# Loading the second x tile ahead of the key weights, and multiplying the first two tiles side by side

## The chip, the cores and the metric

The kernel runs as one program on the 8 cores of one Trainium2 chip. Each core has a matrix engine (TensorE, PE in the profile), VectorE (DVE), ScalarE (ACT), GpSimd (POOL) and SyncE (SP), which here issues all loads and stores; PEld is TensorE loading weights. The metric is the device time in microseconds (us) of the slowest core. Of the kernel before, three runs gave 367.18, 367.49 and 367.85 us; the median is 367.49 us.

## The reference, cut to what matters

Sixteen sequences of 1024 tokens with 512 channels go through one layer: a linear attention with 16 heads and then a feed-forward part, each with a residual and a layer norm behind it. Only the first lines matter here:

```python
qkv = x @ Wqkv.T + bqkv
q, k, v = jnp.split(qkv, 3, axis=-1)
q = rmsnorm(q, gq)
k = rmsnorm(k, gk)
...
q = apply_rope(q, cos, sin)
k = apply_rope(k, cos, sin)
qf = jax.nn.relu(q)
kf = jax.nn.relu(k)
```

What follows (sums of keys and values over a sequence, the output projection, the mixing with the token before, the gate) is left as it is by the change.

## The kernel before, in words

Each core takes two sequences, 2048 tokens, as 16 tiles of 128 tokens. x comes transposed (`x_T`), so that a tile is 128 partitions by 4 chunks of 128 tokens, 256 KB. The three weight matrices for keys (WK), queries (WQ) and values (WV) come in 4 chunks of 128x512 each, 256 KB a chunk, from `w_kqv`.

Every number goes to TensorE as a high part and a low part. ScalarE copies a loaded block into the high part (`x_high`, L622, for a tile of x; `w_high`, L627, for a chunk of weights), and VectorE subtracts that from the block to get the low part (`x_low`, L946; `w_low`, L937). TensorE then needs three matmuls for each chunk: high by high (L400), high by low (L402), low by high (L403). So a product of one tile with one weight matrix is 4 chunks times 3 matmuls, 12 matmuls of 128x512, summed in one bank of PSUM. Before the product the bias is put into the bank: for tiles 0 and 1 of the keys by two small matmuls (`bias_begins`, L391), for the others by a copy on ScalarE (`q_bias`, `v_bias`, L639), which counts up `a_pq` or `a_pv`.

The order of work is written out by hand, one list for each engine; semaphores connect the lists. All loads of the first 40 us go through SP's one queue in the order in which SP's list issues them.

- **SP** loads a row of bias, x tile 0, the four key chunks, x tile 1, the first query chunk, the query bias, the other query chunks, the value chunks, the value bias and so on (L327 to L345).
- **ScalarE** follows that order (L801 to L820): `x_high(0)`, `w_high(WK)`, `x_high(1)`, then the squares of the keys of tile 0 (`k_squares(0)`, L635) between the key and the query chunks, and the two query biases between query chunks.
- **VectorE** likewise (L1114 to L1120).
- **TensorE** (L530 to L548) first runs matmuls on ones into banks that nobody reads (L532, L535), begins the key banks with the bias row (L391), runs two more matmuls on ones (L541) and then does `k_product(0)`, `k_product(1)`, `q_product(0)`, `q_product(1)`, `v_product(0)`, `v_product(1)`. In a product of tile 0 each chunk waits for the low part of its weights (`d_w`), and `k_product(1)` waits for the low part of x tile 1 (`d_x`, 2). The names `psum_k`, `psum_q`, `psum_v` and, for the value product of tile 0, `psum_o` in the profile tell the products apart.

After that the loop over 16 steps goes on (three products, the key-value sum, and later the attention output of an earlier tile in each), then the feed-forward part.

Of the kernel before, what the change touches and what calls it, by code (L numbers as in the profile page):

```python
# [41 lines left out]
def need(eng, sem, count):  # L42

    if count > 0:
        eng.wait_ge(sem, count)


def f32(ap):
    return ap.bitcast(F32)


def postnorm_layer(nc, x, x_T, w_kqv, b_kqv, g_kq, w_out, b_out, g_out, w_ffn, mu_rk,
# [3 lines left out]
    KC = D // P  # L56
# [27 lines left out]
    def sb(name, shape, dt=F32):  # L84
        return ctx.enter_context(nc.sbuf_tensor(name, shape, dt))

    def sem(name):
        return ctx.enter_context(nc.semaphore(name))

    def bank(name):  # L90
        return ctx.enter_context(nc.psum_tensor(name, [P, D], F32))
# [18 lines left out]
    with ctx:  # L110
# [6 lines left out]
        WK, WQ, WV = range(3)  # L117
        wa_hi = sb("wa_hi", [P, 3, KC, D], F32R)
        wa_lo = sb("wa_lo", [P, 3, KC, D], F32R)
# [18 lines left out]
        xT_hi = cut([P, 2, KC, P], F32R)  # L138
        xT_lo = cut([P, 2, KC, P], F32R)
# [65 lines left out]
        psum_q = [bank("psum_q0"), bank("psum_q1")]  # L205
        psum_k = [bank("psum_k0"), bank("psum_k1")]
# [19 lines left out]
        a_w, d_w = [sem(f"a_w{w}") for w in range(3)], [sem(f"d_w{w}") for w in range(3)]  # L226
# [3 lines left out]
        a_x, d_x = sem("a_x"), sem("d_x")  # L230
        t_q, t_k, t_v, t_kv = sem("t_q"), sem("t_k"), sem("t_v"), sem("t_kv")
        a_pq, a_pk, a_pv, a_po = sem("a_pq"), sem("a_pk"), sem("a_pv"), sem("a_po")
# [53 lines left out]
        def _(sp):  # L286
            def load_x(s):
                if s >= 2:
                    sp.wait_ge(d_x, s - 1)
                sp.dma_start(xT_in[:, s % 2], x_T[s]).then_inc(x_loaded[s % 2], 16)  # L290

            def load_w(w, chunks=range(KC)):
                for c in chunks:
                    sp.dma_start(w_stage[w][c], w_kqv[c * P:(c + 1) * P, w * D:(w + 1) * D]) \
                        .then_inc(w_in[w][c], 16)
# [30 lines left out]

            sp.dma_start(bias_row, b_kqv[0:1, WK]).then_inc(row_in, 16)  # L327
            load_x(0)
            load_w(WK)
            load_x(1)  # L330
            load_w(WQ, [0])
            load_bias(WQ)
            load_w(WQ, [1, 2, 3])
# [53 lines left out]
        def _(pe):  # L387
# [6 lines left out]
            def product(psum, lhs_hi, lhs_lo, rhs_hi, rhs_lo, ready=None, onto=False):  # L394


                for c in range(KC):
                    if ready:
                        pe.wait_ge(*ready(c))
                    nc.tensor.matmul(psum, lhs_hi(c), rhs_hi(c), start=(c == 0 and not onto), stop=False,  # L400
                                     skip_group_check=onto)
                    nc.tensor.matmul(psum, lhs_hi(c), rhs_lo(c), start=False, stop=False, skip_group_check=onto)  # L402
                    last = nc.tensor.matmul(psum, lhs_lo(c), rhs_hi(c), start=False, stop=(c == KC - 1),  # L403
                                            skip_group_check=onto)
                return last

            def x_product(psum, s, w):
                return product(psum[:, :], lambda c: xT_hi[:, s % 2, c], lambda c: xT_lo[:, s % 2, c],
                               lambda c: wa_hi[:, w, c], lambda c: wa_lo[:, w, c],
                               (lambda c: (d_w[w], c + 1)) if s == 0 else None, onto=True)  # L410

            def q_product(s):
                pe.wait_ge(a_pq, s + 1)
                x_product(psum_q[s % 2], s, WQ).then_inc(t_q, 1)

            def k_product(s):
                pe.wait_ge(d_x, s + 1)
                need(pe, a_pk, s - 1)
                x_product(psum_k[s % 2], s, WK).then_inc(t_k, 1)

            def v_product(s):
                pe.wait_ge(a_pv, s + 1)
                x_product(v_bank[s], s, WV).then_inc(t_v, 1)
# [107 lines left out]
            for psum in (*psum_q, psum_o, psum_v):  # L531
                last = nc.tensor.matmul(psum[:, :], ones_r[:, 0:P], ones_r[:, :], start=True, stop=True)  # L532
# [7 lines left out]
            for _ in range(2):  # L540
                nc.tensor.matmul(psum_t[:, :], ones_r[:, 0:P], ones_r[:, :], start=True, stop=True)  # L541

            k_product(0)
            k_product(1)
            q_product(0)
            q_product(1)
            v_product(0)
            v_product(1)  # L548
            for s in range(2, MIX_START):
# [68 lines left out]
        def _(act):  # L618
            def x_high(s):
                act.wait_ge(x_loaded[s % 2], 16 * (s // 2) + 16)  # L620
                need(act, t_v, s - 1)
                nc.scalar.activation(xT_hi[:, s % 2], xT_in[:, s % 2], ACT.Copy).then_inc(a_x, 1)  # L622

            def w_high(w, chunks=range(KC)):
                for c in chunks:
                    act.wait_ge(w_in[w][c], 16)
                    nc.scalar.activation(wa_hi[:, w, c], w_stage[w][c], ACT.Copy).then_inc(a_w[w], 1)  # L627
# [5 lines left out]
            def square_sum(src, n, which, done):  # L633

                nc.scalar.activation(squares[:, :], src, ACT.Square,  # L635
                                     accum_out=sum_sq[:, n, which:which + 1]).then_inc(done, 1)

            def bias_ahead(psum, bias, done):
                nc.scalar.activation(psum, bias, ACT.Copy).then_inc(done, 1)  # L639
# [10 lines left out]
            def q_bias(s):  # L650
                if s == 0:
                    act.wait_ge(t_begun, 1)
                    act.wait_ge(bias_in[WQ], 16)
                need(act, d_qp, s - 1)
                if s == TB + 2:
                    act.wait_ge(d_n, KC)
                bias_ahead(psum_q[s % 2][:, :], bias_kqv[:, WQ], a_pq)
# [22 lines left out]
            def k_squares(s):  # L680
                act.wait_ge(t_k, s + 1)
                need(act, a_sq, s)
                need(act, a_so, s - ATTN_LAG)
                square_sum(psum_k[s % 2][:, :], s, SK, a_sk)
# [120 lines left out]
            act.wait_ge(row_in, 16)  # L805
            nc.scalar.activation(row_hi[0:1], bias_row, ACT.Copy).then_inc(a_row, 1)
            x_high(0)
            w_high(WK)
            x_high(1)
            k_squares(0)  # L810
            w_high(WQ, [0])
            q_bias(0)
            w_high(WQ, [1, 2, 3])
            q_bias(1)
            w_high(WV)
            v_bias(0)
            v_bias(1)
# [115 lines left out]
        def _(dve):  # L933
            def w_low(w):
                for c in range(KC):
                    dve.wait_ge(a_w[w], c + 1)
                    nc.vector.tensor_tensor(wa_lo[:, w, c], w_stage[w][c], f32(wa_hi[:, w, c]),  # L937
                                            ALU.subtract).then_inc(d_w[w], 1)
# [5 lines left out]
            def x_low(s):  # L944
                dve.wait_ge(a_x, s + 1)
                nc.vector.tensor_tensor(xT_lo[:, s % 2], xT_in[:, s % 2], f32(xT_hi[:, s % 2]), ALU.subtract) \  # L946
                    .then_inc(d_x, 1)
# [166 lines left out]
            dve.wait_ge(a_row, 1)  # L1114
            nc.vector.tensor_tensor(row_lo[0:1], bias_row, f32(row_hi[0:1]), ALU.subtract).then_inc(d_row, 1)
            x_low(0)
            w_low(WK)
            x_low(1)
            w_low(WQ)
            w_low(WV)  # L1120
            k_gain(0)
# [345 lines left out]
```

## Time and profile before

| | |
|---|---|
| median of 3 runs | 367.49 us (367.18 to 367.85) |
| the profiled execution | 369.85 us |
| its span on the slowest core, core 4 | 368.1 us |
| spans of all 8 cores | 364.9 to 368.1 us |
| PE busy on core 4 | 348.2 us (95%) |
| DVE, ACT, POOL busy on core 4 | 270.6, 226.7, 191.5 us |
| bytes moved on core 4 | 30.84 MB, mean 84 GB/s |

The profiled execution took 369.85 us, and the span of its slowest core, from its first to its last instruction, is 368.1 us, so 1.75 us lie around the span. The profile shows one execution. Each of its rows in the timeline gives a start, a length, engine, line, operation, what is written and read, and in brackets the idle time of the engine ahead of it with what ended that. Matmuls overlap, so a matmul's length is longer than its distance from the next one.

### The profile page before, as it was taken

How to read it: one execution, taken by the hardware profiler on the slowest of the kernel's cores; microseconds unless marked ns; L12 is line 12 of the kernel's file. 1: busy time of each engine (PE TensorE's matmuls, PEld its weight loads, DVE VectorE, ACT ScalarE, POOL GpSimd, SP SyncE). 2: the span in 40 equal slices, each digit the busy share in tenths (PEclk: the TensorE clock that was granted, in tenths of full speed). 3: DMA queues.
4: the chain of work that ended last, by engine and by line, in shares of the span. 5: the costliest groups of instructions: out<-in, count | busy, mean ns of one | idle time of the engine just before them, and what ended most of it. 6: DMA issues, size and time to landing. Idle time of an engine off the chain costs nothing.

```text
span 368.1 us, 6460 instructions; the slowest of 8 cores (364.9 to 368.1 us)
## 1 busy us (share of the span) xinstructions
PE 348.2 (95%) x2167; PEld 282.8 (77%) x2167; DVE 270.6 (74%) x455; ACT 226.7 (62%) x462; POOL 191.5 (52%) x295
## 2 busy tenths in 40 slices
PE   8999999999999999998899998998988998899993
PEld 5787888887677888886688886976966987797973
DVE  3668655555898988885898896897897849583844
ACT  5766656558555656653878475565656767566651
POOL 2036644444346655757462384474573685626353
PEclk9999999999999999999899999999999999999998
DMA  6995001112111121049205241331421434251011
GB/s 181 318 307 167 30 31 29 36 31 68 40 30 47 49 78 59 28 82 230 64 17 98 60 104 65 68 107 59 86 87 59 84 88 106 67 112 44 19 57 57
DMA packets 54947, 30.84 MB, mean 84 GB/s; under 512 B 35585, under 2 KB 44417, under 8 KB 54914
## 3 DMA queue, kind: packets, MB, share of 16 engines
q1 hardware_dynamic: 54914, 30.43, 30.9%
q8 instruction: 17, 0.28, 0.3%
q14 instruction: 16, 0.13, 0.1%
HBM read 22.03 MB, written 8.39 MB: 83 GB/s over the span
## 4 chain that ended last, share of the span: by engine, by line
PE 44%; DVE 20%; POOL 11%; issue 10%; ACT 7%; DMA 4%; SPq 3%; DVEq 0%; ACTq 0%; POOLq 0%
DVE area L1065 4%; PE psum_k L400 4%; PE psum_k L403 4%; PE psum_k L402 4%; PE psum_v L400 4%; PE psum_q L400 4%; PE psum_q L402 3%; PE psum_q L403 3%; PE psum_v L402 3%; PE psum_v L403 3%; POOL inv_std L1303 3%; PE psum_o L400 2%; DVE q_prod L997 2%; DVE stats L1033 2%; PE psum_o L403 2%
## 5 line engine op out<-in xcount | busy, mean ns | idle before, releaser
L1243 POOL TENSOR_TENSOR area<-area 128x256 f32<-128x256 f32 x32 | 24.1, 775 | 49.6 <-DVE area L967 49.6
L1300 POOL TENSOR_SCALAR var_eps<-mean_var 128x1 f32<-128x1 f32 x32 | 10.3, 321 | 62.5 <-DVE mean_var L1035 60.0
L400 PE MATMUL psum_q<-wa_hi,key_hi 128*128 128x256 f32 x128 | 36.6, 286 | 1.0 <-DVE wa_lo L1072 1.0
L400 PE MATMUL psum_v<-wa_hi,area_r 128*128 128x512 f32 (+1 forms) x92 | 36.9, 401 | 0.0
L402 PE MATMUL psum_q<-wa_lo,key_hi 128*128 128x256 f32 x128 | 36.2, 283 | 0.0
L403 PE MATMUL psum_q<-wa_hi,key_lo 128*128 128x256 f32 x128 | 36.2, 283 | 0.0
L402 PE MATMUL psum_v<-wa_lo,area_r 128*128 128x512 f32 (+1 forms) x92 | 35.5, 386 | 0.0
L403 PE MATMUL psum_v<-wa_hi,area_r 128*128 128x512 f32 (+1 forms) x92 | 35.4, 385 | 0.0
L1065 DVE SCALAR_TENSOR_TENSOR area<-area,mu 128x256 f32<-128x256 f32 x64 | 30.6, 535 | 4.5 <-ACT area L756 4.5
L788 ACT ACTIVATE y<-h_sum,shift,inv_std 128x512 f32<-128x512 f32 x16 | 13.1, 819 | 31.0 <-POOL shift L1308 31.0
L768 ACT ACTIVATE wa_hi<-area 128x512 fp32r<-128x512 f32 x32 | 19.6, 625 | 20.1 <-DVE area L1065 20.1
L1243 POOL TENSOR_TENSOR q_ring<-area 128x256 f32<-128x256 f32 x32 | 23.8, 766 | 13.8 <-DVE area L967 13.8
L1335 POOL TENSOR_TENSOR area<-area,y 128x512 f32<-128x512 f32 x15 | 22.7, 1515 | 14.3 <-DVE area L1084 14.3
L1295 POOL TENSOR_TENSOR h_sum<-h_sum,x_res 128x512 f32<-128x512 f32 x16 | 22.5, 1404 | 14.6 <-DVE h_sum L1028 14.6
L400 PE MATMUL psum_o<-fold_hi,qT_hi 128*128 128x512 f32 x64 | 26.7, 418 | 3.4 <-ACT psum_o L639 3.2
L400 PE MATMUL psum_k<-wa_hi 128*128 128x512 f32 x64 | 25.6, 399 | 3.3 <-POOL wa_lo L1341 3.3
L1077 DVE TENSOR_TENSOR area_r<-area,area_r 128x512 fp32r<-128x512 f32 x16 | 17.2, 1073 | 12.6 <-ACT area L779 12.6
L400 PE MATMUL psum_k<-wa_hi,area_r 128*128 128x512 f32 x64 | 25.5, 398 | 0.6 <-DVE wa_lo L937 0.5
L403 PE MATMUL psum_o<-fold_hi,qT_lo 128*128 128x512 f32 x64 | 25.6, 401 | 0.0
L400 PEld LDWEIGHTS psum_q<-wa_hi,key_hi 128*128 128x128 f32 x128 | 24.5, 191 | 1.5 <-issue 1.4
L402 PE MATMUL psum_o<-fold_lo,qT_hi 128*128 128x512 f32 x64 | 25.5, 399 | 0.0
L400 PE MATMUL psum_q<-wa_hi,area_r 128*128 128x512 f32 x64 | 25.4, 397 | 0.0
(184 smaller groups left out, 1072.0 us busy)
## 6 DMA issues: line engine op xcount, KB each, us to landing
area<-x_T SPq DMA_DIRECT2D x16, 256.0 KB, 2.7
x_res<-x SPq DMA_DIRECT2D x16, 256.0 KB, 2.8
y_mid<-y_blocks SPq DMA_DIRECT2D x64, 64.0 KB
area<-y_mid SPq DMA_DIRECT2D x64, 64.0 KB, 2.7
out<-area SPq DMA_DIRECT2D x15, 256.0 KB, 2.0
y<-w_kqv SPq DMA_DIRECT2D x8, 256.0 KB, 6.4
y<-w_ffn SPq DMA_DIRECT2D x6, 256.0 KB, 9.1
q_ring<-w_kqv SPq DMA_DIRECT2D x4, 256.0 KB, 8.3
```

The costliest lines, as they stand in the source:

```text
L400: nc.tensor.matmul(psum, lhs_hi(c), rhs_hi(c), start=(c == 0 and not onto), stop=False, skip_group_check=onto)
L402: nc.tensor.matmul(psum, lhs_hi(c), rhs_lo(c), start=False, stop=False, skip_group_check=onto)
L403: last = nc.tensor.matmul(psum, lhs_lo(c), rhs_hi(c), start=False, stop=(c == KC - 1), skip_group_check=onto)
L768: nc.scalar.activation(hi[:, c:c + 2], mix[:, c:c + 2], ACT.Copy).then_inc(a_m, 1)
L788: nc.scalar.activation(dst, src, ACT.Identity, bias=shift[:, place, n:n + 1], scale=inv_std[:, place, n:n + 1]).then_inc(done, 1)
L1065: nc.vector.scalar_tensor_tensor(out=mix, in0=y_part, scalar=mu[:, 1 - i // KC, c:c + 1], in1=rest, op0=ALU.mult, op1=ALU.add).then_inc(d_ ...
L1077: nc.vector.tensor_tensor(uT_lo[:, 2 * i:2 * i + 2], act_u[:, i], f32(uT_hi[:, 2 * i:2 * i + 2]), ALU.subtract).then_inc(d_ul, 1)
L1243: last = nc.gpsimd.tensor_tensor(parts[0][:, :, side], parts[1][:, :, side], parts[2][:, :, 1 - side], ALU.add)
L1295: nc.gpsimd.tensor_tensor(h_sum[:, n % 2, :], h_sum[:, n % 2, :], x_res[:, n % 2, :], ALU.add) \
L1300: nc.gpsimd.tensor_scalar(var_eps[:, place, n:n + 1], mean_var[:, place, n, 1:2], LN_EPS, None, ALU.add).then_inc(eps_added, 1)
L1303: nc.gpsimd.tensor_tensor(inv_std[:, place, n:n + 1], var_eps[:, place, n:n + 1], half[:, 1:2], ALU.pow).then_inc(inverted, 1)
L1335: nc.gpsimd.tensor_tensor(z[:, t % 2, :], z[:, t % 2, :], y[:, t % Y_RING, :], ALU.add).then_inc(p_z, 1)
```

## The change

SP issues the load of x tile 1 right behind that of tile 0, ahead of the four key chunks. ScalarE and VectorE split x tile 1 before the key chunks. TensorE multiplies tiles 0 and 1 together: for each chunk of the key weights the three matmuls of tile 0 and then the three of tile 1, and the same for the queries. It waits for both tiles' x (`d_x`, 2) ahead of the keys and for both query biases (`a_pq`, 2) ahead of the queries. On ScalarE the two query biases stand together behind the first query chunk, and `k_squares(0)` goes behind the last query chunk. The value products stay as they were.

```diff
             load_x(0)
+            load_x(1)
             load_w(WK)
-            load_x(1)
             load_w(WQ, [0])
...
-                               (lambda c: (d_w[w], c + 1)) if s == 0 else None, onto=True)
+                               (lambda c: (d_w[w], c + 1)) if s == 0 and w == WV else None, onto=True)
+
+            def first_products(psum_pair, w, done):
+
+                for c in range(KC):
+                    pe.wait_ge(d_w[w], c + 1)
+                    for s in (0, 1):
+                        for lhs, rhs in ((xT_hi, wa_hi), (xT_hi, wa_lo), (xT_lo, wa_hi)):
+                            last = nc.tensor.matmul(psum_pair[s][:, :], lhs[:, s, c], rhs[:, w, c], start=False,
+                                                    stop=(c == KC - 1 and lhs is xT_lo), skip_group_check=True)
+                        if c == KC - 1:
+                            last.then_inc(done, 1)
...
-            k_product(0)
-            k_product(1)
-            q_product(0)
-            q_product(1)
+            pe.wait_ge(d_x, 2)
+            first_products(psum_k, WK, t_k)
+            pe.wait_ge(a_pq, 2)
+            first_products(psum_q, WQ, t_q)
             v_product(0)
             v_product(1)
...
             x_high(0)
+            x_high(1)
             w_high(WK)
-            x_high(1)
-            k_squares(0)
             w_high(WQ, [0])
             q_bias(0)
+            q_bias(1)
             w_high(WQ, [1, 2, 3])
-            q_bias(1)
+            k_squares(0)
             w_high(WV)
...
             x_low(0)
+            x_low(1)
             w_low(WK)
-            x_low(1)
             w_low(WQ)
```

On TensorE, behind the last two matmuls on ones, the list before reads as follows (`psum_k0` and `psum_k1` are the key banks of tiles 0 and 1, `d_w0` counts the low parts of the key chunks, `d_x` those of x):

```order
L541 MATMUL psum_t<-ones_r 128x512 x2
L400 MATMUL psum_k0<-wa_hi,area_r 128x512 [waits d_w0,d_x]
L402 MATMUL psum_k0<-wa_lo,area_r 128x512
L403 MATMUL psum_k0<-wa_hi,area_r 128x512
L400 MATMUL psum_k0<-wa_hi,area_r 128x512 [waits d_w0]
L402 MATMUL psum_k0<-wa_lo,area_r 128x512
L403 MATMUL psum_k0<-wa_hi,area_r 128x512
```

and so on for four chunks, and `psum_k1` follows with 12 matmuls behind one wait for `d_x`. The same place in the change:

```order
L552 MATMUL psum_t<-ones_r 128x512 x2
L418 MATMUL psum_k0<-wa_hi,area_r 128x512 [waits d_w0,d_x]
L418 MATMUL psum_k0<-wa_lo,area_r 128x512
L418 MATMUL psum_k0<-wa_hi,area_r 128x512
L418 MATMUL psum_k1<-wa_hi,area_r 128x512
L418 MATMUL psum_k1<-wa_lo,area_r 128x512
L418 MATMUL psum_k1<-wa_hi,area_r 128x512
L418 MATMUL psum_k0<-wa_hi,area_r 128x512 [waits d_w0]
```

Each wait for a key chunk now has six matmuls behind it, where it had three.

On ScalarE the list before, from the first x tile to the value bias (`wa_hi` the high parts of weights, `area_r` those of x; the value bias of tile 0 goes to `psum_o`):

```order
L622 ACTIVATE area_r<-area 128x512
L627 ACTIVATE wa_hi<-y 128x512 x4
L622 ACTIVATE area_r<-area 128x512
L635 ACTIVATE squares,sum_sq<-psum_k0 128x512
L627 ACTIVATE wa_hi<-y 128x512
L639 ACTIVATE psum_q0<-area 128x512
L627 ACTIVATE wa_hi<-y 128x512 x3
L639 ACTIVATE psum_q1<-area 128x512
L627 ACTIVATE wa_hi<-q_ring 128x512 x4
L639 ACTIVATE psum_o<-area 128x512
```

and in the change:

```order
L633 ACTIVATE area_r<-area 128x512 x2
L638 ACTIVATE wa_hi<-y 128x512 x5
L650 ACTIVATE psum_q0<-area 128x512
L650 ACTIVATE psum_q1<-area 128x512
L638 ACTIVATE wa_hi<-y 128x512 x3
L646 ACTIVATE squares,sum_sq<-psum_k0 128x512
L638 ACTIVATE wa_hi<-q_ring 128x512 x4
L650 ACTIVATE psum_o<-area 128x512
```

The split of x tile 1 moved ahead of the key chunks, the two query biases stand together, and the squares of tile 0's keys come behind the query chunks.

## Rows read from the trace of the kernel before

**Rows 1.** Spans and clock: each core's span and mean granted TensorE clock.

```profile
core 1: 365.8 us, clock 0.995
...
core 3: 365.3 us, clock 0.998
core 4: 368.1 us, clock 0.990
```

**Rows 2.** Busy time by stretch, core 4: stretch, length, PE, PEld, DVE, ACT, POOL, granted clock, DMA share, GB/s.

```profile
14.10:19.50 5.40, 5.40 (x25) 4.49 (x24) 4.32 (x8) 4.62 (x10) 0.00 (x0) 1.00 1.03 298
...
25.20:60.00 34.80, 34.80 (x301) 27.63 (x300) 24.50 (x38) 21.42 (x45) 19.91 (x30) 1.00 0.30 93
60.00:100.00 40.00, 40.00 (x290) 30.60 (x289) 24.18 (x38) 24.68 (x55) 16.68 (x26) 1.00 0.14 40
```

**Rows 3.** Timeline of core 4, 6 to 15 us.

```profile
6.60 0.64 PE L541 MATMUL psum_t<-ones_r 128*128 128x512 f32 x2
6.69 0.63 ACT L627 ACTIVATE wa_hi<-y 128x512 fp32r<-128x512 f32 x1 [1.20 <-DMA y<-w_kqv]
...
8.10 0.50 PE L400 MATMUL psum_k<-wa_hi,area_r 128*128 128x512 f32 x1 [0.16 <-DVE wa_lo L937]
...
10.04 0.63 ACT L622 ACTIVATE area_r<-area 128x512 fp32r<-128x512 f32 x1 [0.44 <-DMA area<-x_T]
...
11.45 0.50 PE L400 MATMUL psum_k<-wa_hi,area_r 128*128 128x512 f32 x1
...
12.49 0.59 ACT L639 ACTIVATE psum_q<-area 128x512 f32<-128x512 f32 x1
...
14.31 0.39 PE L400 MATMUL psum_q<-wa_hi,area_r 128*128 128x512 f32 x1
```

**Rows 4.** Timeline of core 1, 4 to 21 us.

```profile
4.98 0.63 ACT L627 ACTIVATE wa_hi<-y 128x512 fp32r<-128x512 f32 x1 [0.52 <-DMA y<-w_kqv]
...
7.07 0.71 PE L541 MATMUL psum_t<-ones_r 128*128 128x512 f32 x2
8.21 1.21 ACT L627 ACTIVATE wa_hi<-y 128x512 fp32r<-128x512 f32 x2 [2.60 <-DMA y<-w_kqv]
...
9.62 0.51 PE L400 MATMUL psum_k<-wa_hi,area_r 128*128 128x512 f32 x1 [1.15 <-DVE wa_lo L937]
...
10.63 0.63 ACT L622 ACTIVATE area_r<-area 128x512 fp32r<-128x512 f32 x1
...
15.00 0.39 PE L400 MATMUL psum_q<-wa_hi,area_r 128*128 128x512 f32 x1
...
19.18 0.60 ACT L639 ACTIVATE psum_o<-area 128x512 f32<-128x512 f32 x1 [0.82 <-DMA area<-b_kqv]
...
20.49 0.39 PE L400 MATMUL psum_o<-wa_hi,area_r 128*128 128x512 f32 x1
```

**Rows 5.** Timeline of core 3, 6 to 18 us.

```profile
6.24 0.62 PE L541 MATMUL psum_t<-ones_r 128*128 128x512 f32 x2
...
9.17 0.50 PE L400 MATMUL psum_k<-wa_hi,area_r 128*128 128x512 f32 x1 [1.62 <-DVE wa_lo L937]
9.51 0.40 PE L402 MATMUL psum_k<-wa_lo,area_r 128*128 128x512 f32 x1
...
14.40 0.39 PE L400 MATMUL psum_q<-wa_hi,area_r 128*128 128x512 f32 x1
...
17.76 0.60 ACT L639 ACTIVATE psum_o<-area 128x512 f32<-128x512 f32 x1
```

**Rows 6.** Timeline of core 4 at 175 us.

```profile
175.65 0.46 PE L435 MATMUL psum_kv<-area 128*32 128x33 f32 x32 [1.98 <-ACT area L705]
```

**Rows 7.** Busy time by stretch of core 4 around that, columns as in Rows 2.

```profile
175.00:177.00 2.00, 1.35 (x36) 1.12 (x37) 1.76 (x3) 2.00 (x5) 1.16 (x2) 0.92 0.41 116
177.00:179.00 2.00, 2.00 (x6) 1.63 (x5) 1.97 (x4) 1.92 (x9) 0.71 (x2) 0.50 0.50 167
179.00:181.00 2.00, 2.00 (x10) 1.59 (x9) 1.51 (x4) 0.69 (x3) 0.00 (x0) 0.73 0.01 2
```

## The prediction

> **What bounds the kernel now.** I read the spans of the cores first. Cores 1 and 3 need 365.8 and 365.3 us; core 4 is the slowest with 368.1 us at the lowest mean clock [rows 1]. Then I read the busy time by stretch: on core 4 TensorE is busy without a gap from 14.10 us to 19.50 us, from 25.20 to 60.00 and from 60.00 to 100.00 [rows 2]. So for a long time after the start every tenth of a microsecond by which the query products start earlier or later should reach the end. The spans bear this out. Core 1 starts the queries at 15.00 us [rows 4] and core 3 at 14.40 us [rows 5]; span less start is 350.8 us on the one and 350.9 us on the other. What differs between these two cores is nearly all in the start. I therefore forecast the start of the query products on each core and add it to the span.
>
> The timelines of the start show what sets it. A load lands, ScalarE makes the high part, VectorE the low part, then TensorE may multiply. From ScalarE's start to the product this takes 6.69 to 8.10 us on core 4 [rows 3] and 8.21 to 9.62 us on core 1 [rows 4], 1.41 us on both. The key products of tile 0 stop between chunks (1.15 us of idle time on core 1 [rows 4], 1.62 us on core 3 [rows 5]). The products of tile 1 start only when its own x has come, at 11.45 us on core 4 [rows 3].
>
> **The loads.** The load of x tile 1 has the size of a chunk, 256 KB, and passes four of them in SP's one queue. Nothing else in the queue moves. I take it that a landing depends on the place in the queue: x tile 1 then lands where the first key chunk did, each key chunk where the next one did, and the last key chunk where x tile 1 did. The first key product can start 1.41 us after ScalarE takes the third load, which is when the second chunk's product started before: 8.10 us on core 4, 9.62 on core 1, 9.17 on core 3 [rows 3 to 5].
>
> **The products.** There are 24 key matmuls and 24 query matmuls before and after; none is added. The 24 query matmuls on core 1 take from 15.00 to 20.49 us, 5.49 us [rows 4]. The first matmul after a wait is followed at 0.34 us (9.17 to 9.51 us [rows 5]) instead of 5.49 / 24 = 0.23 us, so 24 of them behind one wait need 5.49 + 0.11 = 5.60 us. Six matmuls behind each chunk take about 1.4 us. The last key chunk is ready 1.41 us after the old place of x tile 1, at 10.04 + 1.41 = 11.45 us on core 4 and 10.63 + 1.41 = 12.04 us on core 1, ahead of its turn (8.10 + 0.11 + 18 x 0.23 = 12.3 us and 13.9 us). So on these cores only the first chunk is waited for. The queries then start
>
> - on core 4 at 8.10 + 5.60 = 13.70 us, where it was 14.31 us [rows 3]: 0.61 us gained;
> - on core 1 at 9.62 + 5.60 = 15.22 us, where it was 15.00 us [rows 4]: 0.22 us lost;
> - on core 3 at 9.17 + 5.60 = 14.77 us, where it was 14.40 us [rows 5]: 0.37 us lost.
>
> The gain comes where the third load lands early. Where it lands late, the change gives up three matmuls that filled a wait anyway, and the time in which x tile 1 was awaited is too short to pay for that: on core 1 the last of the six loads is taken 10.63 - 8.21 = 2.42 us after the third, while 12 matmuls take 2.75 us.
>
> **The edits on ScalarE and the other waits.** The wait for both query biases costs nothing: on core 4 the first was copied at 12.49 us [rows 3] behind the squares of tile 0's keys, which now come later. Even from there two copies of 0.59 us end at 13.67 us, ahead of 13.70. If that cover went, the queries would wait by as much as the copies are late. The squares of tile 0's keys move behind the query chunks; the value chunks queue behind them. ScalarE is idle for 0.82 us ahead of the value bias on core 1 [rows 4], about what the squares take there, and on core 3 the bias is copied at 17.76 us [rows 5], 2 us ahead of need. So I cost this at nothing too; without this cover the value products would wait for it. VectorE's order only follows. Query chunks are needed half as often as before and load in the same places.
>
> **The sum.** Core 1 is the slowest core without the disturbance that core 4 shows, and stays it: 365.8 + 0.22 = 366.0 us; core 3 comes to 365.3 + 0.37 = 365.7 us. The profiled execution of 369.85 us has 1.75 us around core 4's span. With core 1 in its place it would be 365.8 + 1.75 = 367.55 us, which agrees with the median of 367.49 us. So the disturbance of core 4 is not in the median, and the forecast is 367.49 + 0.22 = **367.7 us**. A measurement of this kernel can tell about 0.2% from no change, 0.73 us; the forecast is no change. Its own range is 367.2 to 368.2 us: the three cores change by -0.61 to +0.37 us, and landings differ from run to run.
>
> **Rival 1, slower: the clock falls in the new wait.** Today the first key product needs only the second load, the first chunk, which core 1 takes at 4.98 us [rows 4], so it follows the matmuls on ones closely; afterwards TensorE waits from their end to the third load's product. That is 6.86 to 9.17 us on core 3, 2.31 us [rows 5], 7.78 to 9.62 us on core 1, 1.84 us [rows 4], and 7.24 to 8.10 us, 0.86 us, on core 4 [rows 3]. The trace has a wait of this length: core 4 idled 1.98 us ahead of its key-value sums at 175.65 us [rows 6], and soon after the granted clock was 0.50, that is 1.2 instead of 2.4 GHz [rows 7]. For the rival speaks that length. Against it speaks that waits of 1.62 us on core 3 and 1.15 us on core 1 in the same start left the clock full [rows 4, 5]. The new waits lie on both sides of the one that cost it. The price: the low clock lasted 0.32 us of the first stretch, 2.00 of the second and 1.08 of the third, 3.4 us [rows 7]. If TensorE multiplies all that time, half of it is lost, 1.7 us; if the first microsecond still lies in the wait, 1.2 us. On core 3 that gives 365.7 + 1.2 to 1.7 = 366.9 to 367.4 us, on core 1 367.2 to 367.7 us, against 365.8 us now: 1.1 to 1.9 us more, so **368.6 to 369.4 us**. One core in most runs is enough, since the slowest counts. The point from which it decides lies between the longest wait that held, 1.62 us, and the one that did not, 1.98 us.
>
> The Trainium skill, "TensorE: Matmul & The Clock Gate", section "Why this matters for your kernels", advises to keep idle gaps between bursts of matmuls under some 3 us to avoid a drop. By that rule none of the new waits would cost the clock, and the sum stays at the forecast. Here the row differs: a wait of 1.98 us was followed by the fall.
>
> **Rival 2, earlier landings.** The 2.60 us that ScalarE idles ahead of the third load on core 1 [rows 4] may belong to the weight chunks or to that execution and not to the place in the queue. Then the key products start earlier, the wait is short and the clock stays. The gain is limited by the value bias: its load keeps its place, and on core 1 its copy ends at 19.18 + 0.60 = 19.78 us, while the value products start at 20.49 us today [rows 4]. That leaves at most 0.71 us: 366.8 us, just inside no change. Where the value bias also lands earlier, as on core 3 (copied at 17.76 us [rows 5]), it could be a little more. For it speaks core 4, where the idle time ahead of the same load was 1.20 us [rows 3]; against it that two of the three cores had the long one.
>
> **How the numbers follow.** The forecast gets 0.45, rival 1 0.43, rival 2 0.12. Of rival 2 I put 0.07 beyond 0.2%, which is the chance of faster; slower is rival 1 with 0.43; the rest, 0.50, is no change. The range of 366.8 to 369.4 us reaches from rival 2's limit to the dear end of rival 1, since both signs beyond the forecast are needed to hold eight in ten.
>
> **What would show it.** In the changed profile, x tile 1's high part should stand right behind that of tile 0, and the first matmul of line 418 1.41 us after ScalarE takes the first key chunk, with 24 key matmuls behind it in about 5.6 us. Span less start of the queries should again be 350.8 to 350.9 us on undisturbed cores. Rival 1 would show as a granted clock of 0.50 between 7 and 13 us on some cores and key matmuls 0.43 us apart. Rival 2 would show as a first key chunk taken before 7 us on all cores, and a value product that waits for the value bias. The prediction is wrong if span less start changes, if chunks behind the first are waited for on the slowest core, or if a query or value product waits for a bias.

## The result, and the profile after

The changed kernel took 388.18, 388.48, 387.46 and 387.72 us, median 387.95 us; the kernel before, run beside it on the same chip, 367.63 us in the median. The ratio is 1.056 (95% interval 1.054 to 1.058): 20 us slower. The forecast was 367.7 us in a range of 366.8 to 369.4 us. The ratio compares executions in which cores ran at a lowered clock with executions of the kernel before in which none did.

The profiled execution took 388.18 us. Its spans and mean granted clocks (four of the eight cores; the others lie between 385.6 and 386.1 us):

```profile
core 1: 385.6 us, clock 0.919
...
core 3: 386.1 us, clock 0.916
core 4: 385.3 us, clock 0.921
...
core 7: 386.4 us, clock 0.917
```

In [rows 1] cores 1 and 3 stood at 0.995 and 0.998. Now every core is 17 to 21 us longer at a mean clock 0.07 to 0.08 lower. No single core is late, so one core's landings cannot be the cause. In the execution of 387.46 us, of which there is no trace, only cores 4 and 5 were long (385.2 and 385.6 us, clock 0.918 and 0.919); the other six took 364.5 to 367.2 us. The busy time by stretch of core 4 tells when the clock was low (columns as in [rows 2]):

```profile
4.00:16.00 12.00, 10.48 (x44) 8.26 (x43) 7.31 (x12) 8.46 (x16) 0.00 (x0) 1.00 0.99 279
16.00:18.00 2.00, 2.00 (x10) 1.64 (x9) 1.87 (x3) 1.47 (x3) 0.00 (x0) 0.93 1.01 314
25.20:60.00 34.80, 34.80 (x253) 27.90 (x252) 21.68 (x34) 18.71 (x38) 17.19 (x26) 0.81 0.26 85
60.00:100.00 40.00, 40.00 (x272) 32.24 (x271) 19.28 (x29) 21.90 (x50) 15.04 (x25) 0.81 0.11 34
100.00:170.00 70.00, 70.00 (x418) 55.38 (x418) 53.37 (x91) 37.11 (x77) 32.80 (x53) 0.81 0.15 42
170.00:180.00 10.00, 10.00 (x74) 8.18 (x73) 6.41 (x12) 5.24 (x13) 3.63 (x7) 0.89 0.32 73
180.00:300.00 120.00, 113.38 (x645) 91.78 (x644) 101.11 (x174) 76.97 (x158) 72.03 (x106) 1.00 0.36 87
```

In the stretches at 0.81 TensorE is busy without a gap, as in [rows 2], so its busy share tells nothing; the counts do. From 25.2 to 60 us it issues 253 matmuls where it issued 301, from 60 to 100 us 272 where it issued 290. Beside the counts stands a granted clock of 0.81 of 2.4 GHz, neither of the two levels that the trace of before had (1.00 and 0.50). It begins between 13.5 and 17.4 us, on both cores of a pair (0 and 1, 2 and 3, and so on) within 0.3 us, and ends between 176 and 178 us on all of them.

The timeline of core 1, the core of [rows 4], at the start:

```profile
7.07 0.85 PE L552 MATMUL psum_t<-ones_r 128*128 128x512 f32 x2
7.23 1.33 ACT L638 ACTIVATE wa_hi<-y 128x512 fp32r<-128x512 f32 x2 [1.12 <-DMA y<-w_kqv]
...
8.73 0.47 PE L418 MATMUL psum_k<-wa_hi,area_r 128*128 128x512 f32 x1 [0.81 <-DVE wa_lo L948]
...
11.94 1.12 ACT L650 ACTIVATE psum_q<-area 128x512 f32<-128x512 f32 x2 [0.90 <-DMA area<-b_kqv]
...
14.29 0.39 PE L418 MATMUL psum_q<-wa_hi,area_r 128*128 128x512 f32 x1
...
18.15 0.60 ACT L650 ACTIVATE psum_o<-area 128x512 f32<-128x512 f32 x1 [0.37 <-DMA area<-b_kqv]
...
20.18 0.43 PE L400 MATMUL psum_o<-wa_hi,area_r 128*128 128x512 f32 x1
20.44 0.43 PE L402 MATMUL psum_o<-wa_lo,area_r 128*128 128x512 f32 x1
...
23.33 0.43 PE L400 MATMUL psum_v<-wa_hi,area_r 128*128 128x512 f32 x1
...
179.26 0.50 PE L400 MATMUL psum_v<-wa_hi,area_r 128*128 128x512 f32 x1
```

In the kernel before, the value product of tile 0 starts at 20.49 us on this core [rows 4], and the last two of these matmuls stand there as:

```profile
23.21 0.39 PE L400 MATMUL psum_v<-wa_hi,area_r 128*128 128x512 f32 x1
...
159.45 0.50 PE L400 MATMUL psum_v<-wa_hi,area_r 128*128 128x512 f32 x1
```

The start itself went well: the first query product stands at 14.29 us, where it stood at 15.00 us [rows 4]. What follows is stretched: the 12 matmuls of tile 0's value product, from 20.18 to 23.33 us, are 3.15 / 12 = 0.2625 us apart, where the same 12 took 2.72 us before, 0.227 us apart. From the first of them to the late value product of the last line it is 179.26 - 20.18 = 159.08 us, and 159.45 - 20.49 = 138.96 us before: 20.1 us more for the same matmuls. From there to the end of the span it is 385.6 - 179.26 = 206.3 us in the change and 365.8 - 159.45 = 206.4 us before. So the whole loss lies between the start and 179 us. The query matmuls themselves, in which the clock fell, take 20.18 - 14.29 = 5.89 us instead of 5.49 us.

### The profile page after: what moved, and what is told of

It reads as the page before. It is cut to its first block, busy times and chain, and to the rows that moved or that the text cites. A ratio compares the mean times of both kernels' runs of the same rounds, so it can differ in the third digit from the quotient of the medians.

```text
span 386.4 us, 6460 instructions; the slowest of 8 cores (385.3 to 386.4 us)
## 1 busy us (share of the span) xinstructions
PE 367.4 (95%) x2167; PEld 300.2 (78%) x2167; DVE 269.4 (70%) x455; ACT 227.2 (59%) x462; POOL 189.3 (49%) x295
## 4 chain that ended last, share of the span: by engine, by line
PE 51%; DVE 19%; POOL 11%; issue 9%; ACT 6%; DMA 1%; DVEq 0%; SPq 0%; POOLq 0%; ACTq 0%
PE psum_v L400 4%; PE psum_k L400 4%; PE psum_k L402 4%; PE psum_k L403 4%; DVE area L1076 4%; PE psum_v L403 4%; PE psum_v L402 4%; PE psum_q L400 4%; PE psum_q L403 4%; PE psum_q L402 4%; POOL inv_std L1314 3%; DVE q_prod L1008 2%; DVE stats L1044 2%; PE psum_o L403 2%; PE psum_o L402 2%
## 5 line engine op out<-in xcount | busy, mean ns | idle before, releaser
L1311 POOL TENSOR_SCALAR var_eps<-mean_var 128x1 f32<-128x1 f32 x32 | 10.7, 335 | 65.5 <-DVE mean_var L1046 63.0
L400 PE MATMUL psum_v<-wa_hi,area_r 128*128 128x512 f32 (+1 forms) x92 | 39.2, 426 | 0.0
L403 PE MATMUL psum_v<-wa_hi,area_r 128*128 128x512 f32 (+1 forms) x92 | 37.7, 409 | 0.0
L402 PE MATMUL psum_v<-wa_lo,area_r 128*128 128x512 f32 (+1 forms) x92 | 37.6, 409 | 0.0
L1039 DVE SCALAR_TENSOR_TENSOR h_sum<-psum_o,rms,gain_o 128x512 f32<-128x512 f32 x16 | 12.0, 750 | 20.1 <-POOL rms L1300 20.1
L767 ACT ACTIVATE area<-area,mu_rest 128x256 f32<-128x256 f32 x56 | 24.5, 498 | 1.6 <-DMA area<-y_mid 1.6
```

The source lines that it names most:

```text
L767: nc.scalar.activation((mix_k, mix_r)[i // KC][:, c], yT[:, b % 2, c, 0:BLK], ACT.Copy, scale=mu_rest[:, 1 - i // KC, c:c + 1]).then_inc(a ...
L1039: nc.vector.scalar_tensor_tensor(out=h_sum[:, n % 2, :], in0=psum_o[:, :], scalar=rms[:, n, SO:SO + 1], in1=gain_o[:, :], op0=ALU.mult, op ...
```

## The experiments

My theory after the result was that the way in which the unbroken run of matmuls on data begins makes the clock fall to 0.81; its rivals were that the order side by side does it by itself, that the earlier loads do, and later that it depends only on how soon after the program's start the run begins. A matmul on ones multiplies a tile filled with 1.0 into a bank that nobody reads; a matmul on data multiplies x or weights. In what follows "a fall" is a clock of 0.81 on at least one pair of cores; in every execution without one all pairs stayed at a mean clock above 0.98. The kernel before had a fall in 5 of its 39 executions (one pair to three, 387 to 400 us), so a single execution decides nothing, and how often it fell is counted. Which pairs fall differs between executions of one kernel.

**Which part of the change.** Three kernels keep its loads and its order on ScalarE and VectorE. The first puts back the products one after the other:

```diff
-            pe.wait_ge(d_x, 2)
-            first_products(psum_k, WK, t_k)
-            pe.wait_ge(a_pq, 2)
-            first_products(psum_q, WQ, t_q)
+            k_product(0)
+            k_product(1)
+            q_product(0)
+            q_product(1)
```

> The loads and splits of the change, but TensorE multiplies one tile after the other as before (keys of tile 0 chunk by chunk, then keys of tile 1, queries of tile 0, of tile 1). Theory 'order' (the side-by-side order of the matmuls itself lowers the granted clock to 0.81): clock 0.99 to 1.00, about 367 to 369 us. Theory 'start' (TensorE going from a wait into one unbroken run of matmuls lowers it): the keys of tile 0 still have short waits between chunks, so also no fall, about 367 to 369 us; a time of about 388 us would speak against both and for the loads.

The second does so for the queries alone, the third for the keys alone.

> Only the keys are side by side, the queries go one tile after the other. Theory 'start': the run from the wait into unbroken matmuls is the same as in the change, so the clock falls to 0.81 and the time is about 388 us. Theory 'order': half of the side-by-side matmuls are left, so either a fall (about 388 us) or, if the queries' part is needed, none (about 367 us).

> Loads of the change, keys one tile after the other, only the queries side by side. Theory 'start': the keys begin with waits between chunks as before, so no fall, about 367 to 368 us. Theory 'order': the side-by-side queries bring the fall, about 388 us.

Measured: loads alone 368.61 us without a fall and 400.69 us with one; keys side by side 386.97 to 388.23 us, a fall in all four executions; queries side by side 367.85 to 369.53 us in four and 387.75 to 400.86 us in four. Without a fall the third kernel is at a ratio of 1.003 (0.999 to 1.006). The spans of the second (four of its cores) show that a fall stays with a pair:

```profile
core 0: 385.2 us, clock 0.920
core 1: 384.5 us, clock 0.921
core 2: 365.1 us, clock 0.995
core 3: 364.8 us, clock 0.995
```

So with the keys side by side the clock fell in every execution. In the two kernels with the keys one after the other it fell in five of ten; whether the loads alone make falls more frequent than the 5 of 39 of the kernel before rests on these ten, and whether the queries' order adds to it they are too few to tell. On the six cores of the second without a fall the queries start at 13.52 to 14.24 us and span less start is 350.9 to 351.3 us.

The loads alone also show the clock of rival 1, on core 2 (columns as above):

```profile
8.90:12.40 3.50, 3.50 (x9) 2.73 (x10) 2.54 (x4) 3.02 (x5) 0.00 (x0) 0.51 0.94 304
12.40:16.00 3.60, 3.60 (x18) 2.95 (x17) 2.27 (x4) 3.32 (x7) 0.00 (x0) 1.00 1.03 315
```

It waited 1.81 us ahead of its first key product; its span was 366.8 us and the time 368.61 us, the lower end of what rival 1 had named.

**Is it the wait?** The change with six more matmuls on ones, so that the wait ahead of the keys is filled:

```diff
-            for _ in range(2):
+            for _ in range(8):
                 nc.tensor.matmul(psum_t[:, :], ones_r[:, 0:P], ones_r[:, :], start=True, stop=True)
```

> The change with six more matmuls on ones behind the two that stand ahead of the keys, so that TensorE waits less (about 1.3 to 2.5 us less) before the first key product. Theory 'start': if matmuls on ones count as load, the step is gone and the clock stays, about 367 us; if they don't, about 388 us. Theory 'order': the fall stays, about 388 us.

Measured: 387.68 and 387.29 us, a fall in both. In the profiled one, cores 2 to 5 fell (385.5 to 385.9 us), cores 0, 1, 6 and 7 did not (364.1 to 365.4 us). Two cores of one execution side by side, stretch, length, PE, clock, DMA share and GB/s; core 0:

```profile
25.20:60.00 34.80, 34.80 (x302) 1.00 0.29 88
60.00:100.00 40.00, 40.00 (x291) 1.00 0.14 40
```

and core 2:

```profile
25.20:60.00 34.80, 34.80 (x252) 0.81 0.29 83
60.00:100.00 40.00, 40.00 (x272) 0.81 0.11 34
```

The same list of instructions issues 302 and 252 matmuls. The wait is not needed for the fall: on core 2, as on 3 and 5, none was left, while core 0 still waited 1.08 us and did not fall.

**A later run on data behind a longer run on ones.** The change with the keys held until the first query chunk, two or three key chunks are split, matmuls on ones in the wait:

```diff
-            for _ in range(2):
+            for _ in range(24):
...
             pe.wait_ge(d_x, 2)
+            pe.wait_ge(d_w[WQ], 1)
             first_products(psum_k, WK, t_k)
```

(for three chunks 12 matmuls and `d_w[WK], 3`, for two chunks 6 and `d_w[WK], 2`).

> The change, but the first key product also waits for the first query chunk to be split (some 4 us later), and 22 more matmuls on ones keep TensorE busy until then. Theory 'steep start' (what brings the clock to 0.81 is that TensorE goes at once from waits or matmuls on ones to an unbroken run of matmuls on data): the step is as steep, so nearly all runs have a pair of cores at 0.81, about 391 us. Theory 'early' (the run must not begin while little time has passed): fewer or none, about 371 us.

> The change, but the first key product waits until three key chunks are split, so that the side-by-side run begins at about 10 to 10.5 us instead of 8.3 to 9.2, with ten more matmuls on ones before it. Theory 'early' in either form: no fall or few, about 369 us. If it falls in all runs, about 390 us, the side-by-side order has a part of its own, as the one-after-the-other run that began at 10.4 to 10.8 us did not fall.

> The change, where the first key product waits until two key chunks are split (one in the change, three in the run named for three chunks), with four more matmuls on ones in that wait. The run on data starts at some 9.5 to 10.5 us. Both theories put it between the change and the run with three chunks: the fall to 0.81 in some executions or on some pairs only, 387 to 389 us in those, and some 368 to 369 us in the others. If it falls in all of them the point lies above 10 us, if in none, below.

And the kernel before with its key products held until all four key chunks are split, 14 more matmuls on ones:

> The kernel before, with its order of loads and of matmuls; only the first key product waits until all four key chunks are split, and 14 more matmuls on ones keep TensorE busy until then. The keys of tile 0 then run without waits between chunks. Theory 'steep start': the clock falls to 0.81 in most runs, about 388 us, though nothing of the change is in it. Theory 'order': no fall, about 368 us. A loss of 1 to 2 us from the later start is in both.

Measured: first query chunk 370.99 to 371.4 us, no fall in four, ratio 1.009 (1.007 to 1.011); three chunks 369.12 to 370.96 us in five of six (ratio 1.006, 1.003 to 1.009) and 403.01 us with a fall in the sixth; two chunks 370.1 us once, 388.54 to 388.75 us with a fall in three of four; before held 368.98 to 370.35 us, no fall in seven, ratio 1.005 (1.003 to 1.006). So the same order side by side runs at the full clock when its start differs. An unbroken run on data by itself does not cause the fall either: in the kernel before held, it stands from 10.4 to 10.8 us on.

**A thinned start.** The change with three matmuls on ones behind each three of the first two key chunks, so that data comes at half the rate:

```diff
+                        if w == WK and c < 2:
+                            for _ in range(3):
+                                nc.tensor.matmul(psum_t[:, :], ones_r[:, 0:P], ones_r[:, :], start=True, stop=True)
```

> The change with three matmuls on ones behind each three of the first two key chunks: for about 5.4 us only half of TensorE's matmuls work on data. 12 matmuls more cost 12 x 0.227 = 2.7 us. Theory 'steep start': the step is halved, few or no runs at 0.81, about 370 us. Theory 'order' (the side-by-side order of the matmuls itself) and theory 'early': the fall stays, about 390 us.

Measured: 369.97 to 371.81 us, no fall in four, ratio 1.008 (1.005 to 1.010). The first data come as early as in the change (7.65 us on the earliest core).

**Data earlier.** Two kernels fill pauses with matmuls of x on itself, into the bank nobody reads: the change in its wait (8 of them), and the kernel before, ahead of and between the key chunks of tile 0:

```diff
+            def fill(n):
+                for c in range(n):
+                    nc.tensor.matmul(psum_t[:, :], xT_hi[:, 0, c % KC], xT_hi[:, 0].rearrange("p c t -> p (c t)"),
+                                     start=True, stop=True)
+            pe.wait_ge(d_x, 1)
+            fill(6)
...
+                if c < KC - 1:
+                    fill(3)
```

> The change with the wait ahead of the keys filled by eight matmuls of the high parts of x tiles 0 and 1 on themselves, into a bank that nobody reads. Theory 'steep start': matmuls on data begin some 3 us earlier, in two bursts of four with a short wait between, so the step is spread and fewer runs fall; about 367 us where none falls. Theory 'early': the load begins still earlier, so all runs fall, about 388 us.

> The kernel before, with its order of loads and products; matmuls of x tile 0 on itself, into a bank that nobody reads, fill TensorE's waits ahead of the keys of tile 0 (six) and between their chunks (three each). Theory 'early': an unbroken run on data now begins before 7 us, so the clock falls to 0.81 in nearly all runs, about 388 us, with nothing of the change in it. Theory 'order': no fall, about 368 us.

Measured: 388.1 to 388.76 us, a fall in all six; and 390.27 to 390.86 us, a fall in all four, ratio 1.061 (1.057 to 1.065). The first says little, as the change itself fell in all four. The second shows that neither the loads nor the order of the change are needed. The timeline of its core 1, where `area_r` alone is x on itself:

```profile
7.07 0.62 PE L541 MATMUL psum_t<-ones_r 128*128 128x512 f32 x2
7.53 1.55 PE L545 MATMUL psum_t<-area_r 128*128 128x512 f32 x6
8.91 0.40 PE L552 MATMUL psum_k<-wa_hi,area_r 128*128 128x512 f32 x1
...
10.51 0.39 PE L554 MATMUL psum_k<-wa_lo,area_r 128*128 128x512 f32 x1
10.74 0.39 PE L556 MATMUL psum_k<-wa_hi,area_r 128*128 128x512 f32 x1
...
11.71 0.43 PE L552 MATMUL psum_k<-wa_hi,area_r 128*128 128x512 f32 x1
11.97 0.43 PE L554 MATMUL psum_k<-wa_lo,area_r 128*128 128x512 f32 x1
```

Data follow the ones without a pause, and at 11.2 us the matmuls go from 0.23 to 0.26 us apart, sooner than in the change.

**The values held.** The change with SP holding the value loads and what follows until the keys of tile 0 are done:

```diff
+            sp.wait_ge(t_k, 1)
             load_w(WV)
```

> The change with the loads from the value chunks on held until the keys of tile 0 are done (about 13 us), so the DMA engines stand nearly idle for some microseconds while TensorE runs unbroken. Theory 'beside the loads': fewer falls, 368 to 371 us with a later value product. Theory 'time': falls as in the change, about 388 us or some more.

Measured: 390.03 to 391.54 us with a fall in three of four, 372.63 us in the other. Fewer loads in flight from 12 to 19 us did not prevent it (a DMA share of 0.66 on core 6). Core 6 (columns as for core 0 above):

```profile
12.00:19.00 7.00, 7.00 (x33) 1.00 0.66 176
19.00:23.00 4.00, 0.82 (x5) 1.00 0.93 254
23.00:32.00 9.00, 9.00 (x69) 1.00 0.98 317
32.00:60.00 28.00, 28.00 (x197) 0.81 0.22 65
```

It ran keys and queries at the full clock, waited for the values, started again at 22.95 us, and fell only at 32.3 us. A fall is thus not tied to the first 20 us.

**Start time, or what stands ahead?** Apart from the kernel before and the thinned start, all kernels so far with few falls began their data later and had more matmuls on ones ahead. Three kernels part the two. One holds all loads behind the bias row until TensorE has done its first matmuls on ones, so that they are issued some 4.4 us later, and has 26 more of these; one has the same loads without the 26; one starts TensorE later too, behind nine memsets on GpSimd:

```diff
+            sp.wait_ge(t_go, 1)
             load_x(0)
             load_x(1)
...
-            for _ in range(2):
+            for _ in range(28):
                 nc.tensor.matmul(psum_t[:, :], ones_r[:, 0:P], ones_r[:, :], start=True, stop=True)
```

> The change with every load behind the bias row held until nine matmuls on ones are done (some 4.4 us later), and 26 more matmuls on ones that keep TensorE busy until the first key product at about 13 us. Loads, splits and products stand to each other as in the change. Theory 'time' (an unbroken run on data brings the clock to 0.81 only when it begins within about the first 9 us of the program): no fall, 388 - 20 + 4.4, about 372 us. Theory 'beside the loads' (the run brings it down because it lies beside the loads and splits of the start for long enough): the fall stays, about 392 us.

> The change, with all loads behind the bias row held until TensorE has done its first matmuls on ones, 4.4 us later, as in the run named for all later, but without its 26 more matmuls on ones: TensorE waits some 4 to 5 us ahead of the first key product. Theory P: no run on ones directly ahead of the data, so the clock falls to 0.81 soon after 14 us or later, 392 to 394 us. Theory T: the run on data starts at 13 us or later, so no fall to 0.81; the wait of over 4 us may cost the full clock for some 3.4 us (0.50 instead of 1.00) around the first key products, so 372 to 374 us.

> The change, with nine more memsets of the ones tile on GpSimd ahead of its start, one after the other, and SP's first load behind them, so that TensorE's matmuls on ones and all loads start some 4.7 us later, in the same relation to each other as in the change. Theory P (what keeps the fall away is a longer run of matmuls on ones ahead of the run on data): the run on ones is no longer than in the change, so the clock falls to 0.81 on some or all pairs within some 8 us of the first key product, and the time is 387.9 + 4.7, some 392 to 393 us. Theory T (what counts is the time since the program's start): the run on data starts at some 13 us, later than in the runs that did not fall, so no fall, and some 367.5 + 4.7, 371.5 to 372.5 us.

Measured: with the 26 matmuls 371.84 to 372.34 us, no fall in four; without them 394.04 to 394.23 us, a fall in all four; whole start later 376.18 us once and 393.74 to 393.83 us, a fall in three of four. The first two kernels differ in nothing but 26 matmuls into a bank that nobody reads, and these save 22 us. They were run on two chips; on the first one's chip other kernels fell (the values held in three of four, the pauses filled with data in four of four), so the chip alone does not explain it. Core 0 with them (columns as before):

```profile
9.60:12.80 3.20, 3.20 (x16) 1.00 0.75 232
12.80:16.40 3.60, 3.60 (x18) 1.00 0.98 294
16.40:22.80 6.40, 6.40 (x30) 1.00 0.98 302
23.00:60.00 37.00, 37.00 (x282) 1.00 0.42 134
```

and without them:

```profile
9.60:12.80 3.20, 0.00 (x0) 0.50 0.79 207
12.80:16.40 3.60, 3.60 (x9) 0.50 0.97 297
16.40:22.80 6.40, 6.40 (x30) 1.00 0.99 313
23.00:60.00 37.00, 37.00 (x261) 0.81 0.43 132
```

The first key product stands at 12.90 us with them and at 12.80 us without. The theory of the time since the start has fallen: both late kernels fall. What was done ahead of the data counts; without the 26 matmuls TensorE waited 5.50 us on core 0 and began its data at 0.50, so the two starts differ in the wait and in the clock as well.

The runs together; a pair counts when its clock was at 0.81 in an execution, and the ones are matmuls on ones:

| kernel | first data matmul, profiled, us | executions with a fall | pairs with a fall |
|---|---|---|---|
| change, wait filled with data | 6.3 to 7.8 | 6 of 6 | 18 of 24 |
| before, pauses filled with data | 6.5 to 7.5 | 4 of 4 | 15 of 16 |
| change, loads later, no ones | 12.2 to 13.5 | 4 of 4 | 8 of 16 |
| change, whole start later | 13.8 to 15.6 | 3 of 4 | 6 of 16 |
| the change | 7.8 to 9.2 | 4 of 4 | 13 of 16 |
| change, six more ones | 8.3 to 9.1 | 2 of 2 | 3 of 8 |
| change, two chunks, four more | 9.0 to 10.3 | 3 of 4 | 5 of 16 |
| change, three chunks, ten more | 9.9 to 11.1 | 1 of 6 | 2 of 24 |
| before held, 14 more | 10.4 to 10.8 | 0 of 7 | 0 of 28 |
| change, query chunk, 22 more | 12.0 to 13.2 | 0 of 4 | 0 of 16 |
| change, loads later, 26 more | 12.4 to 14.1 | 0 of 4 | 0 of 16 |
| change, ones among the keys | 7.7 to 9.5 | 0 of 4 | 0 of 16 |
| change, values held | 7.8 to 9.3 | 3 of 4 | 6 of 16 |
| change, keys alone side by side | 8.0 to 8.7 | 4 of 4 | 5 of 16 |
| change, queries alone side by side | 8.2 to 9.0 | 4 of 8 | 5 of 32 |
| change, loads alone | 8.0 to 8.8 | 1 of 2 | 2 of 8 |
| before | 6.7 to 7.6 | 5 of 39 | 8 of 156 |

## Why the prediction was wrong

**What held.** On cores without a fall, span less start of the queries is 350.9 to 351.3 us (keys side by side), at most 0.4 us above the 350.8 to 350.9 us that were named. The 24 key matmuls took 5.54 to 5.62 us on six cores of the change (14.29 - 8.73 = 5.56 on core 1), where 5.60 was worked out; on cores 6 and 5, where a later chunk was waited for, 6.04 and 6.40 us. The bias copies cost nothing on core 1: the queries' end at 11.94 + 1.12 = 13.06 us, ahead of 14.29, the value bias at 18.75, ahead of 20.18.

**What was off in size.** From ScalarE's take to the first key product it was 1.49 to 1.50 us (8.73 - 7.23 on core 1) and not 1.41. That a landing depends on its place in the queue held on core 4 (chunk taken at 6.79 us, 6.69 in [rows 3]) and missed on core 1, where it was taken at 7.23 us instead of 8.21 [rows 4], as rival 2 had it. The queries started at 13.82, 14.29 and 14.33 us on cores 4, 1 and 3, forecast at 13.70, 15.22 and 14.77. The slowest start was 14.72 us on core 7. With 350.9 us behind it and 1.75 us around, that would be 367.4 us. That this lies near the forecast is in part luck: core 1, which the forecast put last, started 0.93 us sooner than forecast, and core 7 was not in the sum.

**The step that failed** is the first: that every tenth of a microsecond at the start reaches the end and nothing else changes behind it. It took the clock after the start to be 1.00, and rival 1 knew of the level 0.50 alone, for 3.4 us at a time. The one trace of the kernel before did not show 0.81; in five of its 39 later executions it came. In place of the step, span less start is 385.6 - 14.29 = 371.3 us on core 1: some 20.5 us more, at a clock of 0.81 for 159 us. Were all of that time stretched as the clock is, the cost would be 159 x (1 - 0.81) = 30 us. The same matmuls took 159.08 instead of 138.96 us, 1.145 times as long, and lost 20.1 us; the query products, in which the clock fell, lost 5.89 - 5.49 = 0.4 us. Together that is what came.

**Rival 1** named the right engine and the wrong level. In the start of the change's profile no core fell to 0.50 (in executions without a trace it may have: five cores without a fall, one in the change and four with the keys side by side, came to 366.8 to 367.3 us at a mean clock of 0.991 or 0.992, like core 2 of the loads alone): the waits ahead of the keys came out at 0.81 us on core 1, 1.05 on core 3 and 1.52 on core 4. Its price was right where it did occur (loads alone, 368.61 us). Its point of decision was not: with the whole start later, waits of 2.13, 2.84, 2.98 and 3.45 us kept the clock at 1.00 on cores 3, 0, 5 and 6, and waits of 1.78, 2.34 and 2.76 us went with 0.50 on cores 1, 4 and 7. The length of a wait alone does not decide.

**What is shown and what is open.** Shown is that edits to the start alone change how often the clock is lost for the next 160 us. The change, which fell in four of four, fell in 1 of 18 executions with ten to 26 more matmuls on ones ahead of its keys or twelve among them; four or six more were too few (five of six). The kernel before lost the clock in four of four when its pauses were filled with data, and with late loads 26 matmuls on ones made the difference (none of four against four of four). Among kernels with the short run on ones, data that begin at once and without pauses fell the soonest (11 us on the kernel before with its pauses filled). The start sets a chance and not the outcome, as other pairs fell from one execution to the next; what decides on a single pair is open. Open too is why the pauses of the kernel before mostly protect it while the half clock ahead of 16.4 us did not protect core 0 in the kernel with late loads; the picture of a load that rises too steeply fits the first and not the second.

The fall to 0.81 agrees in size with the Trainium skill, "TensorE: Matmul & The Clock Gate", section "Seeing it yourself", which tells of a peak-current limiter that takes a die to 13/16 of the clock (0.8125) once three of its cores run dense matmuls and is not tripped by operands that are all ones. In the traces every fall began in a run of matmuls on data and none in one on ones, which agrees; that current is what trips it, no run here shows. That the whole die goes differs from these runs, where pairs of cores fell and their neighbours stayed at 1.00; and the kernel before ran its dense matmuls on all eight cores without a fall in 34 of 39 executions.

No run beat the kernel before. Cores without a fall end at 364.1 to 365.4 us in the change with six more ones, against 364.9 to 365.8 us on seven cores of before: half a microsecond, which the fall of any one pair loses some forty times over.

## What to carry to other kernels

When an edit makes TensorE start its dense work earlier or with fewer pauses, look at the granted clock of the whole stretch behind it, on every core, before looking at the start itself; a busy share of 100% hides it, and counts of matmuls in equal stretches show it. A gain of tenths at the start can cost a level of the clock for the next 160 us. Price such an edit with a rival for each level that the chip has shown in any execution, the unchanged kernel's included.

## What the runs showed of the hardware that I had not expected

- A third level of TensorE's clock, 0.81 of 2.4 GHz, taken by both cores of a pair within 0.3 us of each other, while other pairs of the die stay at 1.00.
- It lasts 158 to 163 us in all seven kernels whose traces show it, whether it begins at 10.7 us (wait filled with data, core 6) or at 32.3 us (values held, core 6; it ends at 191.1 us). Its end needs no pause: from 170 to 180 us TensorE of core 4 is busy for 10.00 of 10.00 us while the clock rises from 0.81 to 1.00. In five executions without a trace (398.8 to 403.0 us) cores stood at a mean of 0.81 to 0.82 over the whole span, so there it lasted or came again. What ends it was not tried.
- At 0.81 the large matmuls are 0.2625 us apart: 512 columns in that time are 1950 in a microsecond, one for each cycle of 0.81 x 2.4 GHz. At 1.00 they are 2.72 / 12 = 0.227 us apart, 544 cycles of 2.4 GHz. So the lower clock stretches them by 16% and not by 23%. What the 32 further cycles at the full clock are is open.
- 26 matmuls on ones ahead of the data (some 6 us of TensorE) were worth 22 us: 372.2 against 394.2 us.
- A wait of 3.45 us kept the full clock on one core and one of 1.78 us was followed by 0.50 on another, in the same execution (whole start later, cores 6 and 1).
